# Layer two's closing stage moved inside its edge loop programs, with shifted merge pieces and ScalarE one-hots

**Trace summary.** The page is one execution under the profiler, slowest core; times in us unless marked ns, Lnnn a source line. Parts: engine busy times, 40 slices in busy tenths (PEclk is TensorE's granted clock), DMA queues, the critical chain, the costliest instruction groups (busy, mean ns, idle before and its releaser), DMA issues. The chain is left out here.

```text
span 2652.2 us, 52591 instructions
## 1 busy us (share of the span) xinstructions
PE 2071.9 (78%) x11734; PEld 1695.6 (64%) x11735; DVE 1734.7 (65%) x3948; ACT 895.2 (34%) x2665; POOL 1726.1 (65%) x1796
## 2 busy tenths in 40 slices
PE   2399998999999999974756787787777778777752
PEld 1288888998999999964435555555555555555532
DVE  3477765454444444456667888878888888788744
ACT  2344444444444444436741222222222222222223
POOL 1477777777777777720027777777777777777713
PEclk9655555555555555556876777777777777777765
DMA  3544444444444444450699656666666666666621
GB/s 86 158 124 127 122 126 122 131 128 130 130 129 129 130 130 128 135 77 2 229 325 275 165 158 154 160 158 155 158 158 161 159 155 159 157 157 157 157 43 51
DMA packets 276405, 377.66 MB, mean 142 GB/s; under 512 B 70962, under 2 KB 213903, under 8 KB 276353
## 3 DMA queue, kind: packets, MB, share of 16 engines
q0 software_dynamic: 84816, 235.59, 33.4%
q1 hardware_dynamic: 187952, 139.66, 19.4%
q10 hardware_dynamic: 3588, 1.84, 0.3%
HBM read 320.87 MB, written 56.04 MB: 142 GB/s over the span
## 5 line engine op out<-in xcount | busy, mean ns | idle before, releaser
L1694 POOL DMA_INDIRECT kv_<-kv,idx_ x912 | 882.6, 968 | 478.4 <-issue 264.9
L1167 POOL DMA_INDIRECT kv<-kv,idx x808 | 789.8, 978 | 272.5 <-issue 235.3
L1283 PE MATMUL psum<-msg,oh 128*128 128x128 f32 x1616 | 621.0, 488 | 36.0 <-issue 34.3
L2029 PE MATMUL psum<-q,oht_ 128*128 x2736 | 366.2, 255 | 215.6 <-DVE prod_ L1874 189.9
L2029 PEld LDWEIGHTS psum<-q,oht_ 128*128 128x128 bf16 x2736 | 266.3, 104 | 342.3 <-issue 281.1
L1283 PEld LDWEIGHTS psum<-msg,oh 128*128 128x128 f32 x1616 | 433.4, 328 | 61.0 <-issue 61.0
L1230 DVE TENSOR_TENSOR prod<-kv,psum 128x512 f32<-128x512 f32 x202 | 138.9, 688 | 462.8 <-DMA kv<-kv,idx 455.2
L1285 PEld LDWEIGHTS psum<-msg,oh 128*128 128x128 f32 x1616 | 438.1, 331 | 0.0
L2060 PE MATMUL psum<-msg_,oh_ 128*48 128x144 f32 x1824 | 346.1, 354 | 15.2 <-issue 11.0
L1285 PE MATMUL psum<-msg,oh 128*128 128x8 f32 x1616 | 349.0, 290 | 0.0
L1273 PE MATMUL psum<-q,oht 128*128 x2424 | 307.2, 301 | 34.2 <-DVE prod L1230 33.0
(11 more groups left out here) (306 smaller groups left out, 2247.4 us busy)
## 6 DMA issues: line engine op xcount, KB each, us to landing
rows_<-key_rows SPq DMA_DIRECT2D x228, 128.0 KB
rows<-local_rows SPq DMA_DIRECT2D x202, 128.0 KB, 3.3
table<-out_ SPq DMA_DIRECT2D x228, 78.8 KB
kv<-qkv SPq DMA_DIRECT2D x25, 660.0 KB
kv_<-kv,idx_ POOLq DMA_INDIRECT x912
kv<-kv,idx POOLq DMA_INDIRECT x808
q_parts<-q_parts SPq DMA_DIRECT2D x25, 480.0 KB
q<-q_parts SPq DMA_DIRECT2D x25, 480.0 KB, 8.1
```

What stands on the lines that cost most here:

```text
L1167: pool.indirect_dma_start(kv[:, s, i, :], None, net.kv0, bass.IndirectOffsetOnAxis(ap=idx[:, s, i:i + 1], axis=0))\
L1283: pe.matmul(net.psum[:, cols(blocks[i] * D, D)], oh[:, s, i, :], msg[:, s, i, 0:D], start=False, stop=False, skip_group_check=True)
L1694: pool.indirect_dma_start(kv[:, s, i, :], None, net.kv1, bass.IndirectOffsetOnAxis(ap=idx[:, s, i:i + 1], axis=0))\
L2029: last = pe.matmul(ps[:, i * D:(i + 1) * D], oht[:, o, i * P:(i + 1) * P], q1[:, cols(groups[i] * (3 * D) + part * D, D)], start=(part == ...
```

**Starting point.**

| what | value |
|---|---|
| time, median of 3 runs | 2664.17 us (2661.31 to 2665.94) |
| the profiled execution | 2653.85 us; span 2652.2 us |
| stretch 2100 to 2300 us, in the edge loop: PE busy | 154.05 us |
| DVE busy | 164.30 us |
| ACT busy | 43.39 us |
| POOL busy | 152.16 us |
| stretch 2600 to 2620 us: PE busy, granted clock | 12.04 us, 0.50 |
| layer one's ScalarE one-hot: one ACTIVATE 128x128 (L1200), one 128x512 (L1205) | 389 ns, 722 ns |

**Computes.**

```python
h = jnp.maximum(_layernorm(x, axis=-1), 0.0)
x = x + L0(h, src, dst)                      # layer one
h = jnp.maximum(_layernorm(x, axis=-1), 0.0)
x = x + L1(h, edge_index, edge_type_5)       # layer two

# L1, for each of 5 edge types r:
logits = (q * k).sum(-1) / scale + attn_bias[r][None, :]
max_v = segment_max(where(mask, logits, NEG), dst)
exp_l = where(mask, exp(logits - max_v[dst]), 0.0)
attn = exp_l / (segment_sum(exp_l, dst)[dst] + 1e-12)
out = out + segment_sum(attn[:, :, None] * v, dst)
# then
out = out.reshape(n, HIDDEN) @ out_proj_w.T + out_proj_b
h = out + node_embeddings
out = (h - mean(h)) / sqrt(var(h) + LN_EPS) * ln_gamma + ln_beta
```

**Change tried.**

`nodes2` goes; its work is done by a class `Close` at the end of the engines' programs of `edges1`, in tiles that lie over the queries. GpSimd starts to gather a block as soon as the merge piece that it depends on is stored (`pieces`, made in layer one's loop, gives the count to wait for). ScalarE and VectorE make `h` and add the two biases in the steps behind the loop. The embedding `h` is added on TensorE by an identity product, and projection, statistics, scaling and stores go in 5 chunks of 5 blocks. The merge pieces are shifted by 16 tiles: the first holds 16, all later ones 32, and each starts four steps earlier in the schedule. The table's last 64 tiles are zeroed at the end of layer one's loop. The row-place one-hot is made on ScalarE as relu(1 - |place - lane|), with four activations and one more in each step. The deleted `nodes2` and the declarations are left out below.

```diff
 BATCHES = L1.steps // RING
-DRAIN = 28
+DRAIN = 25
...
 PART = UNIT * G
-PARTS = -(-L1.items // PART)
+AHEAD = L1.items % PART
+PARTS = L1.items // PART + 1
+assert 0 < AHEAD < PART and AHEAD % TURN == 0
...
-        chain(dve.tensor_scalar(row, row, float(L1.items * SLOTS - 1), 0.0, ALU.min, ALU.max))
+        chain(dve.tensor_scalar(self.cap[:, :], sub[:, 0:1], float(SUBS), float(L1.items * SLOTS - 1), ALU.is_lt,
+                                ALU.mult))
+        chain(dve.tensor_scalar(row, row, self.cap[:, 0:1], 0.0, ALU.min, ALU.max))
         chain(dve.tensor_copy(net.final[:, :], row))
+        chain(dve.tensor_scalar(group, row, float(SLOTS * (PART - AHEAD)), None, ALU.add))
+        self.quotient(dve, group, group, SLOTS * PART)
+        chain(dve.tensor_scalar(group, group, 16.0, 16.0, ALU.mult, ALU.add))
+        dve.tensor_copy(self.piece_i[:, :], group).then_inc(self.pieces_ready, 1)
...
             over_turns(sp, L0.steps, load)
             it.store(sp)
+            last = net.table[(L1.items - 2 * PART) * SLOTS:, :].rearrange("(p n) c -> p n c", p=P // 2)
+            nothing = net.zeros[0:P // 2, 0:2 * ROW].bitcast(F32)
+            sp.dma_start(last, spread(nothing.unsqueeze(1), [P // 2, SLOTS, ROW])).then_inc(it.stored, 16)
+            sp.wait_ge(it.stored, 16 * 5)
...
+class Close:
+    PARTS = NB // CHUNK
+    TURN0, TURN1 = 4 * BANK, 5 * BANK
+    SUMS = (6 * BANK, 0, 2 * BANK)
...
+    def store(self, sp):
+        for c in range(self.PARTS):
+            b = c * CHUNK
+            sp.wait_ge(self.finished, c + 1)
+            sp.dma_start(self.net.out[b * NODES:(b + CHUNK) * NODES, :].rearrange("(b p) d -> p b d", p=NODES),
+                         self.net.closed[0:NODES, b:b + CHUNK, :]).then_inc(self.stored, 16)
+        sp.wait_ge(self.stored, 16 * self.PARTS)
...
+    def project(self, pe, carried, parts):
+        net = self.net
+
+        def turn(b):
+            pe.wait_ge(self.got[b // CHUNK], 16 * CHUNK)
+            if b >= 2:
+                pe.wait_ge(self.copied, b - 1)
+            pe.transpose(self.turned_at(b), net.got[:, b, 0:D], net.ident[:, :]).then_inc(self.turned, 1)
+
+        def add(b):
+            c = b // CHUNK
+            if b % CHUNK == 0:
+                if c == len(self.SUMS) - 1:
+                    pe.wait_ge(carried, parts)
+                if c >= len(self.SUMS):
+                    pe.wait_ge(self.normed, (c - len(self.SUMS) + 1) * CHUNK)
+            pe.matmul(self.sums(b), net.ident[:, :], net.h[:, b, :], start=True, stop=False)
+            pe.wait_ge(self.copied, b + 1)
+            pe.matmul(self.sums(b), self.at[:, b % 2, :], self.wt[:, :], start=False, stop=True)\
+                .then_inc(self.product, 1)
+
+        pe.wait_ge(self.w_copied, 1)
+        turn(0)
+        for b in range(NB):
+            if b + 1 < NB:
+                turn(b + 1)
+            add(b)
+
+    def scale_rows(self, act):
+        net = self.net
+
+        def copies(c):
+            for b in self.blocks(c):
+                act.wait_ge(self.turned, b + 1)
+                if b >= 2:
+                    act.wait_ge(self.product, b - 1)
+                act.copy(self.at[:, b % 2, :], self.turned_at(b)).then_inc(self.copied, 1)
+
+        def deviation(c):
+            act.wait_ge(self.aggr, (c + 1) * AGGR)
+            act.activation(net.rstd[:, self.part(c)], net.mv[:, self.part(c), 1], ACT.Sqrt, bias=net.eps[:, 0:1],
+                           scale=1.0).then_inc(self.std_ready, 1)
+
+        def normal(c):
+            act.wait_ge(self.scale_ready, 2 * (c + 1))
+            for b in self.blocks(c):
+                act.activation(net.closed[:, b, :], self.sums(b), ACT.Identity, bias=net.shift[:, b:b + 1],
+                               scale=net.rstd[:, b:b + 1]).then_inc(self.normed, 1)
+
+        copies(0)
+        for c in range(self.PARTS):
+            if c + 1 < self.PARTS:
+                copies(c + 1)
+            deviation(c)
+            if c:
+                normal(c - 1)
+        normal(self.PARTS - 1)
+
+    def measure_rows(self, dve):
+        net = self.net
+
+        def measure(c):
+            st, mv, tmp = (t[:, self.part(c), :] for t in (net.st, net.mv, net.tmp_rows))
+            mean, var, half, both = mv[:, :, 0], mv[:, :, 1], tmp[:, :, 0], tmp[:, :, 1]
+            dve.wait_ge(self.product, (c + 1) * CHUNK)
+            for b in self.blocks(c):
+                dve.bn_stats(net.st[:, b, :], self.sums(b)).then_inc(self.stats, 1)
+            dve.wait_ge(self.stats, (c + 1) * CHUNK)
+            dve.tensor_tensor(mean, st[:, :, 1], st[:, :, 4], ALU.add).then_inc(self.aggr, 1)
+            dve.tensor_tensor(half, st[:, :, 1], st[:, :, 4], ALU.subtract).then_inc(self.aggr, 1)
+            dve.tensor_tensor(both, st[:, :, 2], st[:, :, 5], ALU.add).then_inc(self.aggr, 1)
+            dve.wait_ge(self.aggr, c * AGGR + 3)
+            dve.tensor_scalar(mean, mean, 0.5, None, ALU.mult).then_inc(self.aggr, 1)
+            dve.tensor_tensor(half, half, half, ALU.mult).then_inc(self.aggr, 1)
+            dve.tensor_scalar(both, both, 1.0 / D, None, ALU.mult).then_inc(self.aggr, 1)
+            dve.wait_ge(self.aggr, c * AGGR + 6)
+            dve.scalar_tensor_tensor(out=var, in0=half, scalar=0.25, in1=both, op0=ALU.mult, op1=ALU.add)\
+                .then_inc(self.aggr, 1)
+
+        def scale(c):
+            rstd, shift, mean = net.rstd[:, self.part(c)], net.shift[:, self.part(c)], net.mv[:, self.part(c), 0]
+            dve.wait_ge(self.std_ready, c + 1)
+            dve.reciprocal(rstd, rstd).then_inc(self.scale_ready, 1)
+            dve.wait_ge(self.scale_ready, 2 * c + 1)
+            dve.scalar_tensor_tensor(out=shift, in0=mean, scalar=-1.0, in1=rstd, op0=ALU.mult, op1=ALU.mult)\
+                .then_inc(self.scale_ready, 1)
+
+        def finish(c):
+            t = net.closed[:, self.part(c), :]
+            dve.wait_ge(self.normed, (c + 1) * CHUNK)
+            dve.tensor_tensor(t, t, spread(net.vec2[:, 1, :].unsqueeze(1), [P, CHUNK, D]), ALU.mult)\
+                .then_inc(self.v_done, 1)
+            dve.wait_ge(self.v_done, c + 1)
+            dve.tensor_tensor(t, t, net.x[:, self.part(c), :], ALU.add).then_inc(self.finished, 1)
+
+        for c in range(self.PARTS + 1):
+            if c < self.PARTS:
+                measure(c)
+                scale(c)
+            if c:
+                finish(c - 1)
+
...
+        onehot, distances = sems(nc, "m1", "onehot", "distances")
         msg = sb("msg_", [P, RING, G, ROW], F32)
         out = sb("out_", [LANES, RING, G, ROW], F32)
         low = sb("low", [P, 1], F32)
@@ -1697,6 +1882,16 @@
 
             over_units(pool, L1.steps, gather, PEELED)
 
+
+            pool.wait_ge(queries, L1.steps)
+            for b in range(NB):
+                ready = pool.value_load(net.pieces[0:1, b:b + 1], min_val=16, max_val=16 * PARTS)
+                pool.wait_ge(kept, ready)
+                settle(pool, passed_pool)
+                pool.indirect_dma_start(net.got[:, b, :], None, net.table,
+                                        bass.IndirectOffsetOnAxis(ap=net.final[:, b:b + 1], axis=0))\
+                    .then_inc(close.got[b // CHUNK], 16)
+
         @block.sync
         def _(sp):
             def load_queries(c, j):
@@ -1728,35 +1923,44 @@
                 load_rows(n, n)
             for j in range(SUBS):
                 load_queries(0, j)
+
+            def piece(c):
+
+                if isinstance(c, int) and c == 0:
+                    return 0, AHEAD, PART - AHEAD
+                return c * PART - (PART - AHEAD), PART, 0
+
             later = [(c, j) for c in range(1, CHUNKS) for j in range(SUBS)]
 
             def load_borders(c):
 
                 if isinstance(c, int) and c == 0:
                     sp.wait_ge(blank, 7)
-                batches = min(2 * c + 2, BATCHES) if isinstance(c, int) else c * 2 + 2
+                batches = c * 2 + 1
                 for slot in range(RING):
                     sp.wait_ge(stored[slot], batches * 16)
                     settle(sp, passed_sp)
                 if there(c - 1):
                     sp.wait_ge(scaled, c)
                     settle(sp, passed_sp)
-                items = min(PART, L1.items - c * PART) if isinstance(c, int) else PART
+                first, items, skip = piece(c)
                 for side in range(2):
-                    sp.dma_start(vr[side * PART:side * PART + items, :, :].rearrange("p r w -> p (r w)"),
-                                 borders[cols(c * PART, items), side, :, :].rearrange("t r w -> t (r w)"))\
+                    sp.dma_start(vr[side * PART + skip:(side + 1) * PART, :, :].rearrange("p r w -> p (r w)"),
+                                 borders[cols(first, items), side, :, :].rearrange("t r w -> t (r w)"))\
                         .then_inc(vr_loaded, 16)
-                sp.dma_start(neg[:, 1:SEQ + 1], net.chain_rows[0, cols(c * SEQ, SEQ)].partition_broadcast(RH))\
```

(176 more changed lines are left out.)

98 lines of the change are left out of this document (removed).

**Effect.** Change in run time: -1.1%.

The changed kernel took 2633.06 us (median of 4 runs, 2622.17 to 2633.79), the kernel before 2662.74 us on the same chip: a ratio of 0.9886, interval 0.9848 to 0.9923, about 30 us less. Measured once more on another chip, the ratio was 0.9910 (0.9893 to 0.9926), about 24 us less. Executions of one kernel differ by some 10 us, so the stages are compared in the traces, of which there is one for each kernel and experiment.

A forecast was written before the change was run, and what follows sets the result against it. GpSimd was taken to pace layer two's loop, so the gain lay in the tail: projection start 2574 + 22 + 10 + 9 = 2615 against 2652, 37 us less. Predicted 2627 us, 2610 to 2643 holding it 8 times in 10.

The forecast's parts named there:

- The last merge piece at about 2568 us, and the projection 6 us behind it: Tail: last piece expected at about 2568; projection, behind it and ScalarE's remaining activations in program order, starting at about 2574.
- Projection 22 us, end 10 + 9 us: Tail: 25 blocks' projection 22 us; last chunk's statistics, scaling and finishing about 10; then 9 after the last VectorE instruction.
- I give the loop nothing: Layer two's loop: GpSimd sets the pace, VectorE's one-hot (351 ns a step) was off the path, so no gain.
- Zeroing the table may cost some microseconds: End of layer one's loop: zeroing the table there may cost some microseconds, with no exact size given.
- ScalarE as the danger: Layer two's loop: ScalarE's extra 2 us a step delays messages; 0.25 us on 228 steps is 57 us, giving 2684 us.

**Why the prediction was right, and which steps failed.**

The prediction was 2627 us, 37 less than before, within 2610 to 2643; the kernel took 2633.06, 30 less than its neighbour on the chip, and 24 less in a second measurement. The direction and the place of the gain were right; three terms were off and partly cancelled. In the two traces the tail came out 8.9 us longer than the forecast made it (95.1 against 86.2 us), 12.0 us that the sum did not hold were lost ahead of layer two's loop, and the loop gave back 4.0: 37 - 8.9 - 12.0 + 4.0 = 20.1, against 20.3 us between the traces. That 2627 lies so close to 2633 is in part luck of the start: the 37 us were taken from a median of 2664.17 us, and the same kernel later had medians of 2655.07 and 2657.71 us, from which they would give 2618 and 2621, still in the range.

1. *Main cause of the gain: the closing work overlaps, and the tail is 28.3 us shorter.* From the last gather of layer two to the end it was 123.4 us before and 95.1 after. The stretch up to the closing work is 51.4 us in both kernels; what follows shrank from 71.0 to 42.8 us. Two parts were undone one at a time. With the gathers made to wait for the last merge piece, the tail grew by 11.8 us. With the statistics held until all 25 blocks were projected, it grew by 9.7 us. The remaining 7 us or so were not tested singly, and no run undid both parts at once, so it is not shown that the two add up. The gathers' full 31 us were never to be had: 25 blocks need their products anyway, 17.1 us without a pause and 24.1 with the pauses of the changed kernel, and the gathers had hidden them before.

2. *The last merge piece at about 2568 us, and the projection 6 us behind it: the first of these failed, by some 7 us.* Counted from the last gather, the last piece was forecast after about 38 us, since the shift of the pieces was to let the last piece but one finish during the drain (the steps behind the last gather). It came after 45.6, only 2.4 us sooner than before (48.0). The last piece but one came 3.5 us sooner (32.5 instead of 36.0), still behind the drain. The last piece itself took 13.1 us instead of 12.0, with two additions of the biases of 0.81 us each inside it on VectorE. The wait behind it was forecast well: ScalarE's last activations and VectorE's last biases took 5.8 us to the first product. Why the shift moved the pieces so little was not tested by a run.

3. *Projection 22 us, end 10 + 9 us: close, the first in part by luck.* The products took 24.1 us and the rest 18.7. The estimate of 1.1 us a block at half clock held (1.07 in the trace), but 22 was a choice between 27 us at half and 14 at full clock. Without pauses the products took 17.1 us, at a mean granted clock of 0.83; in the changed kernel they stood still for 4.9 us, waiting for ScalarE, and that the sum did not have.

4. *"I give the loop nothing": wrong.* That GpSimd paces the loop was right, but VectorE's one-hot was not off its path: it made GpSimd's own gathers longer. With the one-hot alone moved to ScalarE, in the kernel before, the 912 gathers fell from 968 to 954 ns in the mean and the loop from 1160.3 to 1147.3 us, and the time by about 13 us (ratio 0.9951, 0.9935 to 0.9968). With VectorE's one-hot put back into the changed kernel the mean was 970 ns and the loop 1162.5 us. In the trace of the kernel before, 36 of the 71 gathers that began while this instruction ran took over 1 us, against 2 of 123 that began while it formed the messages and none of 120 while it formed the scores' products (each with one input from PSUM); the median gather is 946 or 947 ns everywhere, so it is a minority that is lengthened. The Trainium skill, "SBUF — State Buffer", section "Who interferes with whom", says that a VectorE instruction with two SBUF inputs contends with a GpSimd instruction that reads SBUF; the one-hot had two such inputs. The traces agree, with 14 ns a gather, as far as the one-hot goes. It is not the only such instruction: in the changed kernel 13 of the 61 gathers that began while VectorE made the one-hot for the queries (one input tensor, in SBUF) took over 1 us, and so did 13 of the 16 that began beside a product of the merge pieces (one input from PSUM). In the changed kernel only 4 to 8 us of the 13 remain; what takes the rest was not isolated.

5. *"Zeroing the table may cost some microseconds": no cost that the traces show.* Issued early in layer one's loop instead of behind it, layer two's first gather came 216.1 us after layer one's last, against 217.5 and 216.2 in two traces of the changed kernel. The cost that was missed lies elsewhere: the count of pieces is derived ahead of layer one's loop, and its first gather came at 119.0 us instead of 114.0, and at 115.1 with the count left out. Besides, layer one's loop took 1040.7 to 1045.1 us in all six traces with the changed code around it, and 1036.1 and 1037.9 in the two without; neither the zeroing nor the count explains it, and its cause stays open.

6. *ScalarE as the danger: it did not come true.* Its one-hot costs about 1.5 us of a 5.07 us step, and GpSimd's waits for messages stayed at 2.7 us of a 300 us stretch (2.1 before).

By parts, in the two traces: +5.0 (ahead of layer one's loop), +6.1 and +0.9 (layer one's loop and its end), -4.0 (layer two's loop), -28.3 (tail), together -20.3 us; in a second trace of the changed kernel +4.3, +2.8, -0.5, -8.0 and -28.4. The tail is the stable term; the loops differ by several us between the two traces, which may be why the two measured ratios differ.

**What to carry to other kernels.**

When a serial stage is folded under another, ask what it had been hiding: here 31 us of gathers had covered products of 17 to 24 us, and undoing the early gathers cost only 12 us, undoing the statistics and scaling chunk by chunk another 10. Work put into an engine's program ahead of the last link takes back some of the overlap: here the activations and biases behind the last piece took 5.8 us, where the change of stage had taken 3.4. And an instruction of an engine with slack can still set the pace if it lengthens the pacing engine's instructions: look at the pacing instruction's mean beside its median, not only at its waits.

**What the runs showed of the hardware that was not expected.**

- GpSimd's indirect gathers in layer two have a median of 946 or 947 ns in every kernel, but their mean lies between 954 and 970 ns. Taking one VectorE instruction of 351 ns a step away lowered it from 968 to 954 ns; over 912 gathers this was 13 us. Half of the gathers that began while that instruction ran (36 of 71) took over 1 us.
- TensorE's granted clock was 0.50, its half level (1.2 GHz), in the first stretch of the products (2589.1 to 2594.8 us), with TensorE busy for 5.63 of 5.70 us. It was 0.98, nearly the full level (2.4 GHz), in the next, and 0.64 in the stretch from 2608.9 us, which came after a pause of 2.66 us for ScalarE's scaling. With the products not interrupted their stretch had a mean of 0.83.
